# The first half's expert choice moved from ahead of the shared jobs to beside the first five of them

### Which function is being tuned?

```python
x = x + 0.5 * ffn(layernorm(x))
x = x + retention(layernorm(x))
x = x + 0.5 * ffn(layernorm(x))

def ffn(xf):                       # xf: 8192 x 128
    shared = gelu(xf @ Wfc_s + bfc_s) @ Wproj_s + bproj_s      # 128 -> 512 -> 128
    probs = softmax(xf @ Wr)                                   # 8 experts
    topk_p, topk_i = top_k(probs, 2)
    gate = zeros(8192, 8).at[rows, topk_i].add(topk_p / topk_p.sum(-1))
    routed = sum(gelu(xf @ Wfc[e] + bfc[e]) @ Wproj[e] + bproj[e]) * gate[:, e] for e in range(8))
    return shared + routed
```

### What does the change do?

The first half's `choose_and_place` no longer runs ahead of the shared jobs. Its steps are spread over VectorE's first five jobs: 13 steps in the first job, after the second job's remainder and ahead of the first job's split, then 1, 14, 12 and 12 steps behind the jobs with indices 1 to 4. TensorE makes the counts behind its job 1 and the totals and positions behind its job 2. The positions are copied from their PSUM bank to SBUF, as the second feed-forward layer's first half did already, and the next turn into that bank waits for the copy. GpSimd computes the row scales of five more tiles ahead of its scatter and three instead of eight between the scatters.

```diff
--- before.py
+++ after.py
@@ -48,6 +48,9 @@
 TURN_AT, SPLIT_AT = (3, 1), 4
 COUNT_AT, PLACE_AT = (14, 5), (16, 7)
 ROUTING_STEPS = ({12: 7, 13: 6, 15: 1, 17: 12, 18: 12, 19: 12}, {3: 5, 4: 8, 6: 1, 8: 18, 9: 18})
+FIRST_COUNT, FIRST_PLACE = 1, 2
+FIRST_STEPS = {0: 13, 1: 1, 2: 14, 3: 12, 4: 12}
+SCALED_FIRST = 5
 SHARED_FIRST = (TILES, 8)
 BESIDE = (HALF_TILES, TILES - 2)
 RESTORED = (14, 15, 8, 9, 10, 11, 12, 13)
@@ -340,7 +343,7 @@
         if at >= back:
             pe.wait_ge(xf_done, at - back + 1)
         if layer == 0 and t == HALF_TILES:
-            pe.wait_ge(slots_done, 1)
+            pe.wait_ge(position_taken, 1)
         bank = t_ps if in_head and t % 2 == 0 else turn_ps
         for j in range(SUB):
             last = pe.transpose(bank[:, j * P:(j + 1) * P], xn_rows(SUB * t + j), ident)
@@ -379,9 +382,6 @@
             if t:
                 score_rows(pe, 0, t - 1)
         score_rows(pe, 0, HALF_TILES - 1)
-        count_rows(pe, 0)
-        total_rows(pe, 0)
-        place_rows(pe, 0)
 
     def tensor_between(pe, layer, i):
         t = BESIDE[layer] + i - TURN_AT[layer]
@@ -389,6 +389,11 @@
             score_rows(pe, layer, t - 1)
         if BESIDE[layer] <= t < TILES:
             turn_rows(pe, layer, t)
+        if layer == 0 and i == FIRST_COUNT:
+            count_rows(pe, 0)
+        if layer == 0 and i == FIRST_PLACE:
+            total_rows(pe, 0)
+            place_rows(pe, 0)
         if i == COUNT_AT[layer]:
             count_rows(pe, 2 * layer + 1)
         if i == PLACE_AT[layer]:
@@ -440,7 +445,7 @@
     def late_placed(pe, b):
 
         if b == LATE_PLACE:
-            pe.wait_ge(position_taken, 1)
+            pe.wait_ge(position_taken, 2)
 
     def shares(job):
 
@@ -777,7 +782,7 @@
         dve.tensor_tensor(ahead, counts_at.unsqueeze(2).to_broadcast(spread), before[0:BLOCKS, 0:BLOCKS].unsqueeze(1).to_broadcast(spread),
                           ALU.mult).then_inc(route, 1)
         yield
-        if q == 2:
+        if half == 0:
             dve.wait_ge(placed, q + 1)
             dve.tensor_copy(big[:, 2 * JOB:3 * JOB], position).then_inc(position_taken, 1)
             position = big[:, 2 * JOB:3 * JOB]
@@ -853,11 +858,11 @@
         dve.wait_ge(placed, q + 1)
         by_column = [P, NE, BLOCKS]
         position = position.rearrange("p (e c) -> p e c", e=NE)
-        if q == 2:
-            dve.wait_ge(position_taken, 1)
+        if half == 0:
+            dve.wait_ge(position_taken, layer + 1)
         dve.tensor_tensor(beyond, position, whole_slots[:].unsqueeze(2).to_broadcast(by_column), ALU.is_ge).then_inc(route, 1)
         yield
-        if q == 2:
+        if half == 0:
             dve.wait_ge(route, base + 25)
         dve.tensor_tensor(slot_part, position, first_slot[:].unsqueeze(2).to_broadcast(by_column), ALU.add).then_inc(route, 1)
         yield
@@ -884,8 +889,6 @@
             if t == 5:
                 split_weights(dve, 0)
         normalise(dve, HALF_TILES - 1)
-        for _ in choose_and_place(dve, 0):
-            pass
 
     late_routing = {}
 
@@ -985,6 +988,7 @@
             counted_here["updates"] += 1
 
         mine, routing = of_layer[layer], choose_and_place(dve, 2 * layer + 1)
+        first_routing = choose_and_place(dve, 0) if layer == 0 else iter(())
         split_x(mine[0])
         if layer == 1:
             shift_rows(dve, 1, BESIDE[1] + 1)
@@ -993,9 +997,15 @@
                 split_x(mine[i + 1])
             if i >= 2 and not mine[i - 2]["routed"]:
                 update(mine[i - 2])
+            if layer == 0 and i == 0:
+                for _ in range(FIRST_STEPS[0]):
+                    next(first_routing)
             split_h(job, 0)
             split_h(job, 1)
             vector_between(dve, layer, i, routing)
+            if i:
+                for _ in range(FIRST_STEPS.get(i, 0)):
+                    next(first_routing, None)
             meanwhile(i)
         for job in mine[-2:]:
             if not job["routed"]:
@@ -1016,7 +1026,7 @@
 
     def pool_route(pool):
         pool.wait_ge(preset, 1)
-        for t in range(HALF_TILES):
+        for t in range(HALF_TILES + SCALED_FIRST):
             row_scale(pool, 0, t)
 
     def slots_of(half, k):
@@ -1035,8 +1045,8 @@
             if layer == 0:
                 pool.wait_ge(cleared[half], 16 * HALF_JOBS)
         for k in ks:
-            if q == 0 and k % 5 == 3 and k // 5 < HALF_TILES:
-                row_scale(pool, layer, HALF_TILES + k // 5)
+            if q == 0 and k % 5 == 3 and k // 5 < HALF_TILES - SCALED_FIRST:
+                row_scale(pool, layer, HALF_TILES + SCALED_FIRST + k // 5)
             if q == 2 and k in (LATE_FIRST, LATE_FIRST + 4):
                 row_scale(pool, layer, BESIDE[1] + (k > LATE_FIRST))
             pool.indirect_dma_start(m["x_slot_rows"][half], slots_of(half, k), xn_rows(half * HALF + k // 2), None)\
```

### What does the profiler show before the change?

The page is one execution under the profiler, slowest core; times in us unless marked ns, Lnnn a source line. Parts: engine busy times, 40 slices in busy tenths (PEclk is TensorE's granted clock), DMA queues, the critical chain, the costliest instruction groups (busy, mean ns, idle before and its releaser), DMA issues.

```text
span 1472.5 us, 31392 instructions
## 1 busy us (share of the span) xinstructions
PE 1304.3 (89%) x10776; PEld 1029.1 (70%) x10776; DVE 1114.5 (76%) x2385; ACT 1014.6 (69%) x1894; POOL 785.7 (53%) x868
## 2 busy tenths in 40 slices
PE   5698899989999499999999899997999999999950
PEld 5487677868887367777777666775777888888840
DVE  5787867655888489999988888884776666788862
ACT  1376568877887277777777667874867888888620
POOL 2288606882575355655623225554726882466476
PEclk9999999999999599999999999998999999999985
DMA  9614346756775354554544324441135775676122
GB/s 287 187 39 154 132 125 190 238 177 178 210 210 161 132 165 157 163 162 133 166 141 138 123 90 154 158 138 32 60 99 161 219 211 177 200 232 199 49 75 77
DMA packets 204990, 224.54 MB, mean 152 GB/s; under 512 B 17824, under 2 KB 159520, under 8 KB 204832
## 3 DMA queue, kind: packets, MB, share of 16 engines
q1 hardware_dynamic: 146208, 167.98, 37.3%
q0 software_dynamic: 16384, 33.59, 7.5%
q10 hardware_dynamic: 42240, 20.98, 4.8%
HBM read 132.29 MB, written 90.19 MB: 151 GB/s over the span
## 4 chain that ended last, share of the span: by engine, by line
PE 42%; DVE 9%; issue 6%; ACT 5%; POOL 1%; DMA 1%; ACTq 0%; DVEq 0%; POOLq 0%; SPq 0%
PE psum L1241 5%; PE psum L1276 5%; PE psum L1261 5%; PE psum L474 3%; PE psum L493 3%; PE psum L476 3%; PE psum L475 3%; PE psum L495 3%; PE psum L494 3%; DVE ret_masked L1568 3%; PE psum L1316 2%; ACT ffn_h L617 2%; PE psum L1212 1%; POOL ring L1068 1%; PE psum L458 1%
## 5 line engine op out<-in xcount | busy, mean ns | idle before, releaser
L1068 POOL DMA_INDIRECT ring<-y_slots,slot x256 | 280.9, 1097 | 196.8 <-DMA y_slots<-ffn_y_rows 79.6
L975 DVE TENSOR_TENSOR ffn_h_lo<-ffn_h,ffn_h_hi 128x1024 fp32r<-128x1024 f32 x224 | 274.5, 1225 | 7.8
L617 ACT ACTIVATE ffn_h<-psum,ffn_w_up 128x512 f32<-128x512 f32 (+1 forms) x384 | 215.0, 615 | 21.6 <-PE psum L476 16.1
L1042 POOL DMA_INDIRECT x_slots<-ffn_xn_late,slot x128 | 159.4, 1245 | 130.5 <-DVE slot L877 92.1
L965 DVE TENSOR_TENSOR ffn_x_lo<-psum,ffn_x_hi 128x512 fp32r<-128x512 f32 x112 | 77.3, 690 | 169.1 <-ACT ffn_x_hi L592 168.6
L1415 ACT ACTIVATE ret_absed<-ret_masked 128x1536 f32<-128x1536 f32 x128 | 189.7, 1482 | 1.8 <-PE psum L1276 0.8
L1409 ACT ACTIVATE ret_masked<-psum 128x256 f32<-128x256 f32 x256 | 98.3, 384 | 118.6 <-DVE ret_masked L1568 117.8
L1568 DVE TENSOR_TENSOR ret_masked<-psum,ret_mask 128x512 f32<-128x512 f32 x256 | 172.6, 674 | 9.3 <-PE psum L1241 9.3
L1042 POOL DMA_INDIRECT x_slots<-xn_early,slot x128 | 143.8, 1124 | 61.9 <-issue 33.8
L973 DVE CAST ffn_h_hi<-ffn_h 128x1024 fp32r<-128x1024 f32 x224 | 155.9, 696 | 6.2 <-PE psum L495 6.2
L474 PE MATMUL psum<-ffn_x_hi,ffn_w_up 128*128 128x512 f32 (+1 forms) x384 | 141.2, 368 | 14.8 <-DVE ffn_x_lo L965 14.8
(11 more groups left out here) (204 smaller groups left out, 3102.4 us busy)
## 6 DMA issues: line engine op xcount, KB each, us to landing
ffn_w_up<-up_rows SPq DMA_DIRECT2D x96, 514.0 KB, 4.3
qk_copies<-ret_parts SPq DMA_DIRECT2D x128, 256.0 KB
ret_qk<-qk_copies SPq DMA_DIRECT2D x32, 1024.0 KB, 5.3
ffn_xj<-x_slots SPq DMA_DIRECT2D x80, 256.0 KB, 4.3
y_slots<-ffn_y_rows ACTq DMA_DIRECT2D x80, 256.0 KB
x_slots<-ffn_y_rows SPq DMA_DIRECT2D x40, 256.0 KB, 4.3
up_rows<-ffn_w_down SPq DMA_DIRECT2D x8, 512.0 KB, 4.1
ring<-y_slots,slot POOLq DMA_INDIRECT x256, 3.3
```

The source lines that it names most:

```text
L617: last = act.activation(to[:, cols], up_ps[c % UP_RING][:, cols], ACT.Gelu_apprx_tanh, bias=added[:, c:c + 1])
L975: dve.tensor_tensor(h_lo[s][:], buf[:], h_hi[s][:].bitcast(F32), ALU.subtract).then_inc(lo_done, 1)
L1042: pool.indirect_dma_start(m["x_slot_rows"][half], slots_of(half, k), xn_rows(half * HALF + k // 2), None)\
L1068: pool.indirect_dma_start(ring[:, k % G_RING, :], None, m["y_slot_rows"][half], slots_of(half, k % BLOCKS))\
```

### How long did it take before?

| | us |
|---|---|
| time, median of 3 | 1478.49 (1476.98 to 1481.96) |
| time of the profiled execution | 1474.37 |
| its span in the profile | 1472.5 |
| TensorE matmul (PE) busy | 1304.3 (89%) |
| VectorE (DVE) busy | 1114.5 (76%) |
| ScalarE (ACT) busy | 1014.6 (69%) |
| GpSimd (POOL) busy | 785.7 (53%) |

### What happened to the run time?

Run time stayed within half a per cent, up by 0.42%.

| | before | after |
|---|---|---|
| time, median, us | 1478.37 | 1485.17 |
| profiled execution / its span, us | 1474.37 / 1472.5 | 1486.07 / 1484.3 |
| TensorE matmul busy, us | 1304.3 | 1300.5 |
| VectorE busy, us | 1114.5 | 1114.2 |

The ratio after to before is 1.0042 (95% interval 1.0028 to 1.0055), a loss of 6.2 us by the ratio (4.1 to 8.1).

The account below looks back on a forecast made before the run. The prediction took the first half's late scatter to bound the kernel: first routed turn about 196 instead of 185.65, all later stages following, so 1478.5 + 10.5 = 1489 us. Range 1482 to 1494; slower 0.83.

Parts of the forecast that it names:

- The jobs' products start near 37.5, about 17 us earlier: First shared job on TensorE: products no longer wait for choosing and placing, starting near 37.5 us instead of 54.65.
- VectorE has no room beside the jobs; five jobs and the routing end near 91.5: VectorE from about 44 us: five jobs (30 us) plus routing (17.3) make slots ready near 91.5, before at 54.
- From the first scatter to the first routed turn about 104 us, turn near 196: First half's scatter: starting at 92 with three row scales inside (about 4 us), first routed turn about 196, before 185.65.
- the case named for the other side: First half's scatter at 1.26 us a piece instead of 1.5: turn at 180, time 1473; faster had chance 0.08.
- The shared jobs finish some 15 us earlier: End of the shared jobs: they finish some 15 us earlier, and TensorE then waits.
- All later stages follow the first routed turn: Everything behind the first routed turn follows it in program order, so about 10.5 us are lost.
- the copy of the positions at 0.7 us: VectorE's choosing and placing: the added position copy costs 0.7 us, within about 17.3 us of routing work.

### Why was the prediction right, and which term of it was too large?

The forecast was a loss of about 10.5 us, to 1489, from a late scatter; measured were 1485.17 us and a ratio of 1.0042, a loss of 6.2 us. **Main cause:** the choosing and placing, moved beside the shared jobs, made the first half's slots 36.7 us later (90.5 instead of 53.8), so the 64 scatters ended at 187.3, and TensorE, which had finished its shared up products at 170.6, waited 20.84 us for the first routed job's rows. The earlier start of the jobs was more than eaten: the first routed turn (TensorE beginning on the first routed job, by turning its rows) stood at 191.44 instead of 185.65. That this wait is what costs is shown from both sides: with half the scatters left out of the changed kernel the turn came at 174.15 and the time was 1466.91; with the kernel before left as it was but for five row scales that GpSimd computes ahead of the scatter, so that it starts at 92.7, the time was 1489.01.

- *The jobs' products start near 37.5, about 17 us earlier.* Right: 37.24, 17.4 us earlier. (TensorE did not stand idle through the whole of the choosing and placing, as the forecast has it: from 40.8 to 49.1 us it made counts, totals and positions and turned the next rows. The term does not hang on that.)
- *VectorE has no room beside the jobs; five jobs and the routing end near 91.5.* Right: the last slot is written at 90.52, with VectorE waiting only 0.44 us from 43.4 on.
- *From the first scatter to the first routed turn about 104 us, turn near 196.* This term was too large: 100.4 us (91.02 to 191.44), and the scatter began 1 us sooner than forecast. The term was the second half's 102.65 us with about 4 us for three row scales added and an unnamed 2.7 taken off for a shorter pitch. The groups of GpSimd give the scatter's own share, for the second half in the kernel before and then for the first half in the kernel after:

```profile
L1042 POOL DMA_INDIRECT x_slots<-ffn_xn_late,slot x64 | 79.2, 1238 | 74.1 <-DVE slot L877 54.9 <-issue 19.2
```

```profile
L1052 POOL DMA_INDIRECT x_slots<-xn_early,slot x64 | 70.3, 1098 | 20.2 <-issue 18.5 <-DVE slot L882 1.5 <-POOL rstd L1025 0.2
```

  The 64 scatters needed 70.3 us instead of 79.2, and the gaps between them 0.9 less; the three row scales with their waits took 7.7 us and not 4, so two errors partly cancelled. A scatter is drawn out by what VectorE does beside it: 28 of the second half's took over 1.2 us, and 15 of the first half's here. In the timeline of after every scatter from 171.17 on, beside a VectorE that had nothing left to do, takes 0.95 or 0.96 us, 1.26 apart; that was the pace of the case named for the other side, and it came for 13 of the 64.
- *The shared jobs finish some 15 us earlier.* A little less: their last up product ended 12.5 us earlier (170.6 to 183.1), since TensorE also waited for VectorE, which was at the routing, 4.37 us before the first down product.
- *All later stages follow the first routed turn.* Right: over twelve kernels, with the turn between 174 and 196 us, the median time minus the turn was 1289.8 to 1293.7 us.

The forecast counted the copy of the positions at 0.7 us. In the changed kernel it costs no more, for TensorE's position products are ready by then. With all the steps packed into the first job, and no row scales ahead of the scatter, VectorE waited 4.7 us for them. That version took 1483.26 us although its scatter had ended 11 us before the load of the first routed rows went out: it lost in the shared jobs themselves. That the scatter's start decides is therefore shown for the changed kernel, and not for every order of these steps.

The idea of starting the jobs early was sound. With the steps under the first job's up products, the positions read from their bank and a row scale ahead of every fourth scatter, the kernel takes 1465.56 us, 0.9915 (0.9896 to 0.9935) of the kernel before.

### What carries over to other kernels?

Work that is moved beside other work is not gone: find the engine that now does both, and then what hangs on its last step. If a long serial transfer hangs on it, the step's delay goes straight into the next stage, however early the work around it started. And where two engines feed each other in small steps (row statistics, row scales, scatters), try several spacings: in one and the same order of the rest, five scatters between row scales made VectorE wait 13.7 us, three made GpSimd wait 11.0, and with four neither waited for the other.

### What did the runs show of the hardware?

A scatter issued by GpSimd takes 0.95 or 0.96 us while VectorE does nothing. One that starts while VectorE works on the hidden rows, from SBUF to SBUF, with at least 0.17 us still to run, ends 0.82 to 0.91 us after the end of that instruction: it took 1.48 to 1.67 us behind the difference (1.23 us long, two inputs), 1.01 to 1.48 behind a rounding copy (0.69 us) and 1.02 to 1.14 behind a product with a constant (0.69 us), in the kernel after and in that kernel with the difference made such a product. Not every instruction of VectorE does this. Five scatters of the kernel after that started while it took a remainder out of PSUM, with 0.2 to 0.6 us of it to run, took 0.95 or 0.96, and two beside row statistics, which it reads from SBUF (0.35 us to run, in the kernel with the product), took 0.96.

Overlap alone does not tell the causes apart. Of the 186 first-half scatters looked at in three traces (before, after, and a kernel with a row scale ahead of every third scatter) 60 took over 1.2 us; 56 of these overlapped a difference of hidden rows, against 43 of the 126 short ones, but a rounding copy stands right ahead of each difference. With the difference made a product, 3 of 64 were long instead of 15, since the copies and the shorter products leave less to wait for.

The Trainium skill, page "SBUF — State Buffer", section "Who interferes with whom", says that a VectorE instruction with two SBUF inputs contends with a GpSimd instruction that reads SBUF; the runs agree. The same section counts copies, casts and products with a constant that run in a two-port mode among what contends; the casts and the products here hold the scatters too, and whether they run in that mode no run shows.
